# Key/value arithmetic by centred weights, gate logits transposed, in a graph and expert kernel on one core

## The chip, the cores and the metric

One Trainium2 core runs the whole program. The metric is the device time of one execution in microseconds; lower is better. TensorE is called PE below, VectorE DVE, ScalarE ACT, GpSimd POOL, and SyncE SP.

## The reference, cut to what matters

```python
# x: 6250 nodes x 256; src, dst: 206250 edges
xn = layernorm(x)
# graph part: four products of xn; for both directions of each edge
#   msgs = segment sums of relu(msg_in[rows] + msg_out[cols]);  h = relu(xn @ Wr + br + msgs @ Wo + bo)
# linear attention, 4 heads of 64:
q, k, v = (heads(xn @ w.T) for w in (wq, wk, wv))
k = (k - mean(k)) * rsqrt(var(k) + 1e-5) * ln_k_g + ln_k_b      # per head, over 64 features
v = (v - mean(v)) * rsqrt(var(v) + 1e-5) * ln_v_g + ln_v_b
kv = einsum('bhsd,bhse->bhde', k, v) / 6250                     # summed over all nodes
x = x + h + (q @ kv) @ wo.T + bo
# experts: gate logits, softmax over 8, first maximum, rank in the expert, capacity 977
logits = layernorm(x) @ gate_w + gate_b
x = x + y_of_the_chosen_expert * probability
```

## The kernel before, in words

Nodes lie as 125 partitions x 50 tiles. Stages run one after the other, each in a block of its own with a barrier behind it: `project` (products of xn, tables in DRAM), `edges`, `general` (a fallback that the data doesn't take), `nodes` (output projection and gate logits of each tile), `route` (softmax and slots), `experts`.

`edges` takes the edges in 101 windows of 4 chunks c = 0 to 3; a chunk is 4 streams of 128 edges. In each chunk POOL gathers the 4 streams' rows from DRAM into `gb` (L777), PE spreads the window's own rows into PSUM `p_bc` (L1080), DVE adds both (L851, two halves), ACT applies relu (L1012), PE sums the rows into `p_win` (L1094), and DVE counts mirrored edges (L860). PSUM `p_bc` has one buffer, so the spreading of chunk c + 1 waits for the addition of chunk c. A gather into chunk c's buffer waits for the sums and the count that read it in the window before. At the start of each window PE also carries the window sum over (L1101), and ACT evicts it (L1022). The order on each engine is that of `step`.

Into windows 0 to 49 the helper `gather_kv(t, c)` lays one node tile's part of the attention (keys and values, each 4 heads): c = 0, PE multiplies xn by `wkv` into `p_kv` (L1115); c = 1, DVE takes the 8 means and subtracts them into `cen` (L896 to L898), ACT squares `cen` (L1035); c = 2, DVE sums the squares (L901), ACT takes the root (L1038); c = 2.5, that is behind everything else of chunk 2, DVE divides (L905, L906); c = 3, DVE multiplies by the gains and adds the biases (L911, L913), PE multiplies values by keys for two pairs of heads (L1120); c = 0 of the next window, DVE adds the product to `kacc` (L919). On DVE a piece stands ahead of its chunk's addition L851. `fold` behind window 49 turns the sum into one matrix in `wkv`, for which ACT loads three matrices (L1043 to L1047); `use_kv` applies it in the later windows. In windows 2 to 33, and again after `fold`, `shifts` adds four comparisons (L880) for each window on DVE.

`nodes` is a pipeline over the tiles: transposes (L1512, L1522), output product (L1502), gate product into `p_g` (L1531), and the logits (L1460, DVE). `route` begins on DVE with 17 memsets and a maximum over the logits (L1611).

## Time and profile before

| | |
|---|---|
| median of 3 runs | 3165.32 us (3162.05 to 3166.07) |
| profiled execution, its own time | 3164.82 us |
| span of that profile | 3163.1 us |
| PE, DVE, ACT, POOL busy | 72%, 70%, 41%, 58% of the span |

The last instruction's chain of waits runs through `experts` alone, so it says nothing of `edges`. There the rows below show busy times by stretch, when windows begin (the evictions L1022), and what each engine did in a window.

### The profile page before, as it was taken

How to read it: one execution, taken by the hardware profiler on the slowest of the kernel's cores; microseconds unless marked ns; L12 is line 12 of the kernel's file. 1: busy time of each engine (PE TensorE's matmuls, PEld its weight loads, DVE VectorE, ACT ScalarE, POOL GpSimd, SP SyncE). 2: the span in 40 equal slices, each digit the busy share in tenths (PEclk: the TensorE clock that was granted, in tenths of full speed). 3: DMA queues.
4: the chain of work that ended last, by engine and by line, in shares of the span. 5: the costliest groups of instructions: out<-in, count | busy, mean ns of one | idle time of the engine just before them, and what ended most of it. 6: DMA issues, size and time to landing. Idle time of an engine off the chain costs nothing. (4 is left out here: it accounts for less than half of the span.)

```text
span 3163.1 us, 50163 instructions
## 1 busy us (share of the span) xinstructions
PE 2263.0 (72%) x12124; PEld 897.9 (28%) x12124; DVE 2200.0 (70%) x4346; ACT 1298.8 (41%) x1771; POOL 1841.4 (58%) x1971
## 2 busy tenths in 40 slices
PE   2994676766777776666666666666665894999997
PEld 1441111111111111111111111111111773666575
DVE  4785888989889878878778777766665565223222
ACT  1652444444444444434444444444443331333322
POOL 2533766666677766757777777777775342122322
PEclk7997766677676777768878888878887897999999
DMA  7657888888888888878898888988986763122420
GB/s 176 198 183 209 255 249 246 249 248 249 249 245 252 249 249 248 249 218 276 274 274 276 276 275 275 275 275 272 276 273 186 229 193 91 56 75 92 94 55 1
DMA packets 274887, 679.48 MB, mean 215 GB/s; under 512 B 75305, under 2 KB 112364, under 8 KB 274443
## 3 DMA queue, kind: packets, MB, share of 16 engines
q0 software_dynamic: 139360, 500.09, 52.5%
q1 hardware_dynamic: 116122, 172.42, 18.3%
q10 hardware_dynamic: 19336, 6.16, 0.8%
q8 instruction: 30, 0.49, 0.1%
q14 instruction: 39, 0.32, 0.0%
HBM read 593.03 MB, written 91.44 MB: 216 GB/s over the span
## 5 line engine op out<-in xcount | busy, mean ns | idle before, releaser
L777 POOL DMA_INDIRECT gb<-gtab,gidx x1616 | 1546.0, 957 | 628.4 <-issue 468.2
L1012 ACT ACTIVATE gb<-gb 128x1024 f32<-128x1024 f32 x808 | 853.9, 1057 | 1193.8 <-DVE gb L851 1161.2
L851 DVE TENSOR_TENSOR gb<-gb,p_bc 128x1024 f32<-128x1024 f32 x808 | 948.6, 1215 | 233.9 <-DMA gb<-gtab,gidx 219.3
L1080 PE MATMUL p_bc<-win,hotT 32*128 32x512 bf16 x4848 | 429.7, 467 | 633.4 <-DVE gb L851 606.2
L1094 PE MATMUL p_win<-gb,edge_hot 128*32 128x512 f32 x3232 | 619.2, 850 | 51.1 <-ACT gb L1012 47.7
L1080 PEld LDWEIGHTS p_bc<-win,hotT 32*128 32x128 bf16 x4848 | 99.7, 101 | 1090.5 <-DVE gb L851 946.7
L860 DVE SCALAR_TENSOR_TENSOR equal<-gb,p_op 128x512 bf16<-128x512 int16 x404 | 273.7, 677 | 0.0
L1765 POOL DMA_INDIRECT out<-y,slot_out x64 | 66.0, 1032 | 341.6 <-DVE y L1852 325.4
L1895 PE MATMUL p_y<-w,hT 128*128 128x256 f32 x1024 | 222.4, 379 | 0.7 <-ACT hT L1783 0.7
L1883 PE MATMUL p_hid<-tokT,w 128*128 128x512 f32 (+1 forms) x512 | 211.1, 573 | 0.9 <-DVE tokT L1821 0.9
L1895 PEld LDWEIGHTS p_y<-w,hT 128*128 128x128 f32 x1024 | 193.9, 190 | 27.5 <-ACT hT L1783 1.5
L568 PE MATMUL p_col<-w,xT 128*125 128x512 f32 x400 | 181.3, 596 | 0.0
L1101 PE MATMUL p_win<-wres,shift 128*128 128x512 f32 x200 | 172.0, 954 | 0.0
L880 DVE SCALAR_TENSOR_TENSOR same<-p_op,key_f 128x404 bf16<-128x404 f32 x256 | 147.5, 576 | 33.4 <-DVE same L880 32.8
L1094 PEld LDWEIGHTS p_win<-gb,edge_hot 128*32 128x32 f32 x3232 | 72.0, 123 | 301.8 <-ACT gb L1012 274.3
L1833 DVE TENSOR_TENSOR y<-p_y,b 128x256 f32<-128x256 f32 x64 | 27.2, 425 | 183.8 <-PE p_y L1895 183.8
L1783 ACT ACTIVATE hT<-p_hid,b1c 128x512 f32<-128x512 f32 (+1 forms) x128 | 84.0, 668 | 155.1 <-PE p_hid L1883 155.0
L1883 PEld LDWEIGHTS p_hid<-tokT,w 128*128 128x128 f32 x512 | 97.2, 190 | 110.7 <-issue 108.9
L1115 PE MATMUL p_kv<-wkv,edge_xc 128*125 128x512 f32 x200 | 102.2, 635 | 13.3 <-DMA lnb<-in_L_mix_ln_v_b 12.4
L1790 ACT ACTIVATE y<-y,gatec 128x256 f32<-128x256 f32 x64 | 32.5, 508 | 181.0 <-DVE y L1833 181.0
L1816 DVE COPY b1c<-b1T 128x8 f32<-128x8 f32 (+1 forms) x8 | 1.4, 171 | 149.0 <-ACT hT L1783 149.0
L1502 PE MATMUL p_h<-wo,mT 128*125 128x256 f32 x400 | 102.5, 400 | 3.0 <-ACT mT L1479 2.0
(253 smaller groups left out, 2339.8 us busy)
## 6 DMA issues: line engine op xcount, KB each, us to landing
win<-wtab SPq DMA_DIRECT2D x404, 96.0 KB
gb<-gtab,gidx POOLq DMA_INDIRECT x1616
msum<-wres SPq DMA_DIRECT2D x388, 64.0 KB
wtab<-ws SPq DMA_DIRECT2D x50, 336.0 KB
w<-in_L_ffn_w SPq DMA_DIRECT2D x16, 1024.0 KB, 6.9
rows<-relrows SPq DMA_DIRECT2D x404, 32.0 KB
gtab<-gs SPq DMA_DIRECT2D x50, 224.0 KB
nparts<-msum SPq DMA_DIRECT2D x50, 224.0 KB
```

The source lines that it names most:

```text
L568: last = nc.tensor.matmul(pt[0:P, s % 2, :], xT[:, s % 2, k, :], w[:, k, c * D:(c + 2) * D], start=(k == 0), stop=(k == 1))
L777: pool.indirect_dma_start(gb[:, c, s, :], None, tabs.gather, bass.IndirectOffsetOnAxis(gidx[:, b, s, c:c + 1], 0)).then_inc(s_g[c], 16)
L851: V.tensor_tensor(gb[:, c, u, 0:2 * D], gb[:, c, u, 0:2 * D], p_bc[:, u, :], ALU.add).then_inc(s_add, 1)
L860: V.scalar_tensor_tensor(equal[:, :, :], listed[:, c, :, :], 0.0, own_p[:, b, :, c:c + 1].to_broadcast([128, NS, NB]), ALU.add, ALU.is_equ ...
L880: V.scalar_tensor_tensor(same[:, 0:CUT], key_p, 0.0, key[:, bass.ds(off + (h * CUT + 1), CUT)], ALU.add, ALU.is_equal, accum_out=sacc[:, b ...
L1012: S.activation(gb[:, c, u, 0:2 * D], gb[:, c, u, 0:2 * D], ACT.Relu).then_inc(s_relu, 1)
L1080: last = T.matmul(p_bc[:, u, :], hotT[strip, b, c * 128:(c + 1) * 128], win[strip, b, k, :], start=(k == 0), stop=(k == 2))
L1094: last = T.matmul(p_win[u * W:(u + 1) * W, b, :], hot[:, b, u, c, :], gb[:, c, u, 0:2 * D], start=(c == 0), stop=final)
L1101: last = T.matmul(p_win[:, b, :], shift[:, :], wres[:, 1 - b, :], start=False, stop=not end)
L1502: last = nc.tensor.matmul(p_h[0:P, b, 0:D], mT[:, b, k, :], wo[:, k, :], start=(k == 0), stop=(k == 3))
L1883: last = nc.tensor.matmul(p_h[:, g % 4, 0:half.stop - half.start], w1[:, b, k, f * 128:(f + 1) * 128], tokT[:, k, half], start=(k == 0), s ...
L1895: last = nc.tensor.matmul(p_y[:, j % 2, 0:D], hT[:, f, j * 128:(j + 1) * 128], w2[:, b, f, :], start=(f == 0), stop=(f == F - 1))
```

## The change: what it does, and the diff

The mean over a head's 64 features is subtracted from the key and value weights once, in `centre()`, ahead of the windows, so `p_kv` is already centred: the steps L896 to L898 go, and ACT squares `p_kv`. Gains and biases leave the windows too (L911, L913 go). The division writes into `kvg`, whose 65th column per head stays 1. PE then makes 8 products for each tile in place of 2: keys with that column of ones (65 columns), by the values of each head and by ones, into 64 partitions each. `fold` works the gains and biases in, on sums. The loads of `wq` and `woT` move from ACT in `fold` to SP ahead of the windows; that of Wr stays, and is waited for in `use_kv`. In `nodes` the gate weights are stationary and 125 tokens moving, so the logits come as 8 partitions x 125; they are kept in `x_sb`. In `route` PE makes 50 transposes of them ahead of the maximum, which now reads PSUM.

```diff
--- before.py
+++ after.py
...
@@ -648,14 +647,18 @@
...
-        hs = sb(st, "hs", [128, 3, 8])
-        kacc = sb(st, "kacc", [128, D])
+        kvg = sb(st, "kvg", [128, 8, HD + 1])
+        hs = sb(st, "hs", [128, 2, 8])
+        kacc = sb(st, "kacc", [128, 2, 2, HD + 1])
...
@@ -743,9 +746,14 @@
...
-            for k, name in enumerate(("L0_mix_ln_k", "L0_mix_ln_v")):
-                sp.dma_start(lng[:, k, :], a[name + "_g"].unsqueeze(0).to_broadcast([128, HD])).then_inc(s_kw, 16)
-                sp.dma_start(lnb[:, k, :], a[name + "_b"].unsqueeze(0).to_broadcast([128, HD])).then_inc(s_kw, 16)
+            for k, name in enumerate(("_g", "_b")):
+                sp.dma_start(lnk[:, k, :], a["L0_mix_ln_k" + name].unsqueeze(0).to_broadcast([128, HD])
+                             ).then_inc(s_kw2, 16)
+                for h in range(2):
+                    sp.dma_start(lnv[h * HD:(h + 1) * HD, k:k + 1], a["L0_mix_ln_v" + name].unsqueeze(1)
+                                 ).then_inc(s_kw2, 16)
+            sp.dma_start(wq[:, :, :], a["L0_mix_wq"].rearrange("(k p) n -> p k n", p=128)).then_inc(s_kw2, 16)
+            sp.dma_start(wo[:, :, :], a["woT"].rearrange("(k p) n -> p k n", p=128)).then_inc(s_kw2, 16)
             sp.wait_ge(s_flag, 11)
             spread_out(key, tabs.key)
...
             V.memset(eps[:, :], EPS).then_inc(s_kc0, 1)
...
             V.memset(kvT[:, :, :], 0.0).then_inc(s_kc0, 1)
-            dve.wait_ge(s_kc0, 3)
+            V.memset(kvg[:, :, :], 1.0).then_inc(s_kc0, 1)
+            dve.wait_ge(s_kc0, 4)
...
@@ -884,50 +893,58 @@
...
+            def centre():
+                w8 = wkv[:, :, :].rearrange("p k (g d) -> p (k g) d", d=HD)
+                dve.wait_ge(s_kw, 16 * 2)
+                flink(V.tensor_reduce(wmean[:, :], w8, AXX, ALU.add))
+                flink(V.tensor_scalar_mul(wmean[:, :], wmean[:, :], 1.0 / HD))
+                flink(V.tensor_tensor(w8, w8, wmean[:, :].unsqueeze(2).to_broadcast([128, 16, HD]), ALU.subtract))
+
             def gather_kv(t, c):
...
-                if c == 1:
-                    dve.wait_ge(s_kp, t + 1)
-                    link(8 * t + 1, V.tensor_reduce(hs[0:P, 0, :], kv8, AXX, ALU.add))
-                    link(8 * t + 2, V.tensor_scalar_mul(hs[0:P, 0, :], hs[0:P, 0, :], 1.0 / HD))
-                    V.tensor_tensor(cen8, kv8, wide(hs[0:P, 0, :]), ALU.subtract).then_inc(s_kc, 1)
                 if c == 2:
                     dve.wait_ge(s_ksq, t + 1)
-                    link(8 * t + 4, V.tensor_reduce(hs[0:P, 1, :], sq[0:P, :].rearrange("p (g d) -> p g d", d=HD),
+                    link(3 * t + 1, V.tensor_reduce(hs[0:P, 0, :], sq[0:P, :].rearrange("p (g d) -> p g d", d=HD),
                                                     AXX, ALU.add))
                 if c == 2.5:
                     dve.wait_ge(s_kstd, t + 1)
-                    link(8 * t + 5, V.reciprocal(hs[0:P, 2, :], hs[0:P, 2, :]))
-                    link(8 * t + 6, V.tensor_tensor(kvg[0:P, :].rearrange("p (g d) -> p g d", d=HD), cen8,
-                                                    wide(hs[0:P, 2, :]), ALU.mult))
-                if c == 3:
-                    if not past(t, 1):
-                        dve.wait_ge(s_kw, 16 * 6)
-                    link(8 * t + 7, V.tensor_tensor(kv4, kv4, lng[0:P, :, :].unsqueeze(2).to_broadcast([P, 2, H, HD]),
-                                                    ALU.mult))
-                    V.tensor_tensor(kv4, kv4, lnb[0:P, :, :].unsqueeze(2).to_broadcast([P, 2, H, HD]),
-                                    ALU.add).then_inc(s_kc, 1)
+                    link(3 * t + 2, V.reciprocal(hs[0:P, 1, :], hs[0:P, 1, :]))
+                    V.tensor_tensor(kvg[0:P, :, 0:HD], kv8, hs[0:P, 1, :].unsqueeze(2).to_broadcast([P, 8, HD]),
+                                    ALU.mult).then_inc(s_kc, 1)
                 if c == 0 and past(t, 1):
                     dve.wait_ge(s_ks, t)
                     if past(t, 2):
                         dve.wait_ge(s_free, t - 1)
-                    V.tensor_tensor(kacc[:, :], kacc[:, :], p_kv[:, 0:D], ALU.add).then_inc(s_free, 1)
+                    V.tensor_tensor(kacc[:, :, :, :], kacc[:, :, :, :],
+                                    p_kv[:, 0:4 * (HD + 1)].rearrange("p (g k d) -> p g k d", g=2, k=2), ALU.add
+                                    ).then_inc(s_free, 1)
 
...
+                dve.wait_ge(s_kw2, 16 * 8)
+                gk, bk = (lnk[:, k, :].unsqueeze(1) for k in range(2))
+                V.tensor_tensor(kpart[:, :, 0, :], kacc[:, :, 0, 0:HD], gk.to_broadcast([128, 2, HD]), ALU.mult
+                                ).then_inc(s_kT, 1)
+                V.tensor_tensor(kpart[:, :, 1, :], kacc[:, :, 1, 0:HD], gk.to_broadcast([128, 2, HD]), ALU.mult
+                                ).then_inc(s_kT, 1)
+                dve.wait_ge(s_kT, 2)
                 for hp in range(2):
...
+                    V.scalar_tensor_tensor(kpart[:, hp, 0, :], lnk[:, 1, :], kacc[:, hp, 0, HD:HD + 1],
+                                           kpart[:, hp, 0, :], ALU.mult, ALU.add).then_inc(s_kT, 1)
+                V.scalar_tensor_tensor(kpart[:, :, 1, :], bk.to_broadcast([128, 2, HD]), float(N), kpart[:, :, 1, :],
+                                       ALU.mult, ALU.add).then_inc(s_kT, 1)
+                dve.wait_ge(s_kT, 5)
+                V.tensor_scalar(kpart[:, :, 0, :], kpart[:, :, 0, :], lnv[:, 0:1], 1.0 / N, ALU.mult, ALU.mult
+                                ).then_inc(s_kT, 1)
+                V.tensor_scalar(kpart[:, :, 1, :], kpart[:, :, 1, :], lnv[:, 1:2], 1.0 / N, ALU.mult, ALU.mult
+                                ).then_inc(s_kT, 1)
+                dve.wait_ge(s_kT, 7)
+                for h in range(2):
+                    r = slice(h * HD, (h + 1) * HD)
+                    V.tensor_tensor(kvT[r, :, r], kpart[r, :, 0, :], kpart[r, :, 1, :], ALU.add).then_inc(s_kT, 1)
                 dve.wait_ge(s_fold, 1)
...
+            centre()
...
@@ -1031,21 +1049,19 @@
...
                 if c == 1:
-                    act.wait_ge(s_kc, 8 * t + 3)
-                    S.activation(sq[0:P, :], cen[0:P, :], ACT.Square).then_inc(s_ksq, 1)
+                    act.wait_ge(s_kp, t + 1)
+                    if past(t, 1):
+                        act.wait_ge(s_kc, 3 * t - 2)
+                    S.activation(sq[0:P, :], p_kv[0:P, :], ACT.Square).then_inc(s_ksq, 1)
...
                 act.wait_ge(s_free, TT)
-                act.dma_start(kvg[:, :].rearrange("p (k n) -> p k n", k=2),
-                              a["L0_mix_wq"].rearrange("(k p) n -> p k n", p=128)).then_inc(s_kw2, 16)
-                act.dma_start(sq[:, :].rearrange("p (k n) -> p k n", k=2),
-                              a["woT"].rearrange("(k p) n -> p k n", p=128)).then_inc(s_kw2, 16)
                 act.dma_start(wkv[:, :, 0:D], a["L0_gnn_Wr"].rearrange("(k p) n -> p k n", p=128)
-                              ).then_inc(s_kw2, 16)
+                              ).then_inc(s_kw, 16)
...
             def gather_kv(t, c):
...
-                        pe.wait_ge(s_kw, 16 * 6)
+                        pe.wait_ge(s_flag, 14)
...
                 if c == 3:
-                    pe.wait_ge(s_kc, 8 * t + 8)
-                    for hp in range(2):
-                        last = T.matmul(p_kv[:, hp * 128:(hp + 1) * 128], kvg[0:P, D + hp * 128:D + (hp + 1) * 128],
-                                        kvg[0:P, hp * 128:(hp + 1) * 128], start=True, stop=True)
+                    pe.wait_ge(s_kc, 3 * t + 3)
+                    for k in range(2):
+                        for g in range(H):
+                            at = (2 * (g // 2) + k) * (HD + 1)
+                            stat = ix.ones[0:P, 0:HD] if k else kvg[0:P, H + g, 0:HD]
+                            last = T.matmul(p_kv[(g % 2) * HD:(g % 2 + 1) * HD, at:at + HD + 1], stat, kvg[0:P, g, :],
+                                            start=True, stop=True)
                     last.then_inc(s_ks, 1)
...
-                pe.wait_ge(s_kT, 4)
-                pe.wait_ge(s_kw2, 16 * 3)
+                pe.wait_ge(s_kT, 9)
...
             def use_kv(j, c):
                 if c == 0:
+                    pe.wait_ge(s_kw, 16 * 3)
...
@@ -1457,8 +1477,9 @@
...
                     dve.wait_ge(s_gate, s - 2)
-                    nc.vector.tensor_tensor(logits[0:P, bass.ds(s - 3, 1), :], p_g[0:P, 1 - b:2 - b, 0:NE],
-                                            bg[0:P, :].unsqueeze(1), ALU.add).then_inc(s_lg, 1)
+                    dve.wait_ge(s_xb, s - 2)
+                    nc.vector.tensor_scalar(x_sb[0:NE, bass.ds(s - 3, 1), 0:P], p_g[0:NE, 1 - b:2 - b, 0:P],
+                                            bg[:, :], None, ALU.add).then_inc(s_lg, 1)
...
@@ -1528,13 +1549,13 @@
...
                     for k in range(2):
-                        last = nc.tensor.matmul(p_g[0:P, b, 0:NE], x2T[:, b, k, :], gw[:, k, :],
+                        last = nc.tensor.matmul(p_g[0:NE, b, 0:P], gw[:, k, :], x2T[:, b, k, :],
                                                 start=(k == 0), stop=(k == 1))
                     last.then_inc(s_gate, 1)
...
@@ -1584,6 +1607,9 @@
...
+            for t in range(TT):
+                last = nc.tensor.transpose(p_lg[0:P, t * NE:(t + 1) * NE], x_sb[0:NE, t, 0:P], ident[0:NE, 0:NE])
+            last.then_inc(s_lg, 1)
...
-            lg, pr, ht, bf, tm = (x[0:P, :, :] for x in (logits, probs, hot, before, tmp))
+            lg, pr, ht, bf, tm = (x[0:P, :, :] for x in
+                                  (p_lg[:, 0:TT * NE].rearrange("p (t e) -> p t e", e=NE), probs, hot, before, tmp))
...
+            dve.wait_ge(s_lg, 1)
...
```

## Rows read from the trace of the kernel before

**Rows 1.** By stretch: us; PE, PEld, DVE, ACT, POOL busy; clock; DMA share; GB/s.

```profile
502.31:1056.78 554.47, 389.87 (x2250) 99.30 (x2250) 498.15 (x952) 248.44 (x302) 385.87 (x400) 0.70 0.83 248
1056.78:1387.39 330.61, 227.10 (x1358) 57.44 (x1350) 266.45 (x451) 149.07 (x182) 230.20 (x240) 0.73 0.84 250
...
2099.52:2401.38 301.86, 198.26 (x1290) 46.82 (x1290) 205.34 (x346) 138.26 (x151) 228.58 (x241) 0.80 0.89 273
```

**Rows 2.** Timeline of ACT: evictions of windows 0, 48, 52 and 96.

```profile
324.95 0.59 ACT L1022 COPY wres<-p_win 128x512 f32<-128x512 f32 x1
...
1387.39 0.57 ACT L1022 COPY wres<-p_win 128x512 f32<-128x512 f32 x1
...
1477.87 0.57 ACT L1022 COPY wres<-p_win 128x512 f32<-128x512 f32 x1
...
2361.54 0.57 ACT L1022 COPY wres<-p_win 128x512 f32<-128x512 f32 x1
```

**Rows 3.** The page's costliest groups, POOL's gathers; and one in the timeline.

```profile
L777 POOL DMA_INDIRECT gb<-gtab,gidx x1616 | 1546.0, 957 | 628.4 <-issue 468.2
...
1161.99 0.95 POOL L777 DMA_INDIRECT gb<-gtab,gidx  x1 [0.30 <-issue]
```

**Rows 4.** Groups of instructions by line: two of the five that go.

```profile
L913 DVE TENSOR_TENSOR kvg<-kvg,lnb 125x512 f32<-125x512 f32 x50 | 34.6, 692 | 1.7
...
L896 DVE TENSOR_REDUCE hs<-p_kv 125x8 f32<-125x512 f32 x50 | 34.5, 690 | 53.5 <-PE p_kv L1115 53.5
```

**Rows 5.** Timeline of window 35 to 36 in order: chunks 3, 0 and 1.

```profile
1152.91 2.34 DVE L851 TENSOR_TENSOR gb<-gb,p_bc 128x1024 f32<-128x1024 f32 x2
1153.05 1.23 PE L1120 MATMUL p_kv<-kvg 125*128 125x128 f32 x4 [1.25 <-DVE kvg L913]
...
1155.31 1.47 PE L1080 MATMUL p_bc<-win,hotT 32*128 32x512 bf16 x12 [1.04 <-DVE gb L851]
...
1156.81 2.35 DVE L851 TENSOR_TENSOR gb<-gb,p_bc 128x1024 f32<-128x1024 f32 x2 [0.47 <-PE p_bc L1080]
...
1160.44 2.32 PE L1115 MATMUL p_kv<-wkv,edge_xc 128*125 128x512 f32 x4
...
1162.69 0.82 PE L1080 MATMUL p_bc<-win,hotT 32*128 32x512 bf16 x12
...
1164.34 2.34 DVE L851 TENSOR_TENSOR gb<-gb,p_bc 128x1024 f32<-128x1024 f32 x2
```

**Rows 6.** Timeline of PE: the values-by-keys product a window later; pairs in `route`.

```profile
1175.74 0.71 PE L1120 MATMUL p_kv<-kvg 125*128 125x128 f32 x4 [0.50 <-DVE kvg L913]
...
2658.94 2.31 PEld L1593 LDWEIGHTS p_list<-x_sb 125*128 125x128 f32 x20 [0.61 <-DVE x_sb L1654]
2658.94 2.50 PE L1593 MATMUL p_list<-x_sb 125*128 125x128 f32 x20 [0.42 <-DVE x_sb L1654]
```

**Rows 7.** Timeline of the fold.

```profile
1398.79 1.00 DVE L927 TENSOR_SCALAR kvT<-kacc 64x64 f32<-64x64 f32 x4
...
1405.95 2.04 PE L1128 MATMUL p_kv<-sq,kvT 128*128 128x256 f32 x4 [9.28 <-DMA wkv<-in_L_gnn_Wr]
```

**Rows 8.** Timeline of the first window, start of the key/value product.

```profile
295.55 3.78 PE L1115 MATMUL p_kv<-wkv,edge_xc 128*125 128x512 f32 x4 [12.44 <-DMA lnb<-in_L_mix_ln_v_b]
```

**Rows 9.** Timeline of `nodes`, PE: the gate product, and transposes of 125 columns.

```profile
2550.70 0.50 PE L1531 MATMUL p_g<-gw,x2T 128*125 128x8 f32 x4
...
2552.86 0.59 PE L1512 MATMUL p_mT<-ident,nparts 125*128 125x125 f32 x4
```

**Rows 10.** Head of `route`: busy times of a stretch, and the timeline.

```profile
2638.00:2642.00 4.00, 0.00 (x0) 0.00 (x0) 3.83 (x12) 0.00 (x0) 0.00 (x0) 0.50 0.00 0
...
2632.19 0.06 DVE L1608 MEMSET rank<- 128x1 f32 x1 [1.32 <-PEq L1331]
...
2634.34 0.57 DVE L1611 TENSOR_REDUCE col<-logits 125x50 f32<-125x400 f32 x1
...
2651.48 7.04 PE L1593 MATMUL p_list<-x_sb 125*128 125x128 f32 x40 [8.53 <-DVE x_sb L1654]
```

More of the change, by code:

```diff
@@ L98, in graph_moe_kernel @@
             general(nc, sem, sb, ps, tabs, msum, ident, upper, pcol, ix)
-        logits = sb(ctx, "logits", [128, TT, NE])
         slots = Slots()
@@ L105, in graph_moe_kernel @@
         ex = Expert(a, sem, sb, ctx)
-        nodes(nc, a, ex, sem, sb, ps, msum, ntab, ident, x_sb, keep, logits, out)
-        route(nc, sem, sb, ps, upper, x_sb, keep, logits, slots)
+        nodes(nc, a, ex, sem, sb, ps, msum, ntab, ident, x_sb, keep, out)
+        route(nc, sem, sb, ps, ident, upper, x_sb, keep, slots)
         experts(nc, ex, sem, sb, ps, ntab, ident, keep, slots, out)
@@ L650, in edges @@
         wkv = sb(st, "wkv", [128, 2, 2 * D])
-        lng = sb(st, "lng", [128, 2, HD])
-        lnb = sb(st, "lnb", [128, 2, HD])
+        lnk = sb(st, "lnk", [128, 2, HD])
+        lnv = sb(st, "lnv", [128, 2])
+        wq = sb(st, "wq", [128, 2, D])
+        wo = sb(st, "woT", [128, 2, D])
         xc = sb(st, "edge_xc", [128, 2, P])
-        cen = sb(st, "cen", [128, 2 * D])
+        wmean = sb(st, "wmean", [128, 16])
         sq = sb(st, "sq", [128, 2 * D])
-        kvg = sb(st, "kvg", [128, 2 * D])
-        hs = sb(st, "hs", [128, 3, 8])
-        kacc = sb(st, "kacc", [128, D])
+        kvg = sb(st, "kvg", [128, 8, HD + 1])
+        hs = sb(st, "hs", [128, 2, 8])
+        kacc = sb(st, "kacc", [128, 2, 2, HD + 1])
+        kpart = sb(st, "kpart", [128, 2, 2, HD])
+        mid = sb(st, "kv_mid", [128, 2 * D])
         kvT = sb(st, "kvT", [128, 2, 128])
@@ L815, in _ @@
             V.memset(eps[:, :], EPS).then_inc(s_kc0, 1)
-            V.memset(kacc[:, :], 0.0).then_inc(s_kc0, 1)
+            V.memset(kacc[:, :, :, :], 0.0).then_inc(s_kc0, 1)
             V.memset(kvT[:, :, :], 0.0).then_inc(s_kc0, 1)
-            dve.wait_ge(s_kc0, 3)
+            V.memset(kvg[:, :, :], 1.0).then_inc(s_kc0, 1)
+            dve.wait_ge(s_kc0, 4)
             dve.sem_inc(s_pair, 1)
@@ L923, in fold @@
                 dve.wait_ge(s_free, TT)
-                for hp in range(2):
-                    for h in range(2):
-                        r = slice(h * HD, (h + 1) * HD)
-                        V.tensor_scalar_mul(kvT[r, hp, r], kacc[r, hp * 128 + h * HD:hp * 128 + (h + 1) * HD],
-                                            1.0 / N).then_inc(s_kT, 1)
+                dve.wait_ge(s_kw2, 16 * 8)
[5 more added lines that the diff above has]
+                dve.wait_ge(s_kT, 2)
+                for hp in range(2):
+                    V.scalar_tensor_tensor(kpart[:, hp, 0, :], lnk[:, 1, :], kacc[:, hp, 0, HD:HD + 1],
[11 more added lines that the diff above has]
+                    V.tensor_tensor(kvT[r, :, r], kpart[r, :, 0, :], kpart[r, :, 1, :], ALU.add).then_inc(s_kT, 1)
                 dve.wait_ge(s_fold, 1)
-                V.tensor_copy(cen[:, :], p_kv[:, :]).then_inc(s_free, 1)
+                V.tensor_copy(mid[:, :], p_kv[:, :]).then_inc(s_free, 1)
                 dve.wait_ge(s_fold, 2)
@@ L1033, in gather_kv @@
                 if c == 1:
[L1034 to L1035 removed]
+                    act.wait_ge(s_kp, t + 1)
+                    if past(t, 1):
+                        act.wait_ge(s_kc, 3 * t - 2)
+                    S.activation(sq[0:P, :], p_kv[0:P, :], ACT.Square).then_inc(s_ksq, 1)
                 if c == 2:
[L1037 to L1038 removed]
+                    act.wait_ge(s_kc, 3 * t + 1)
+                    S.activation(hs[0:P, 1, :], hs[0:P, 0, :], ACT.Sqrt, bias=eps[0:P, :],
                                  scale=1.0 / HD).then_inc(s_kstd, 1)
@@ L1133, in fold @@
                     for k in range(2):
-                        last = T.matmul(p_kv[:, m * D:(m + 1) * D], kvg[:, k * D + m * 128:k * D + (m + 1) * 128],
-                                        cen[:, k * D:(k + 1) * D], start=(k == 0), stop=(k == 1))
+                        last = T.matmul(p_kv[:, m * D:(m + 1) * D], wq[:, k, m * 128:(m + 1) * 128],
+                                        mid[:, k * D:(k + 1) * D], start=(k == 0), stop=(k == 1))
                 last.then_inc(s_fold, 1)
@@ L1327, in pipeline, with nodes @@
         step(s, s % slots)
-def nodes(nc, a, ex, sem, sb, ps, msum, ntab, ident, x_sb, keep, logits, out):
+def nodes(nc, a, ex, sem, sb, ps, msum, ntab, ident, x_sb, keep, out):
     with ExitStack() as st:
@@ L1534, in _, with route @@
             pipeline(pe, step, TT, -1, TT + 1, 2, 4)
-def route(nc, sem, sb, ps, upper, x_sb, keep, logits, slots):
+def route(nc, sem, sb, ps, ident, upper, x_sb, keep, slots):
     PARTS = 5
@@ L1563, in route @@
         p_list = ps(st, "p_list", [128, 512])
+        p_lg = ps(st, "p_lg", [128, 512])
+        s_lg = sem("r_lg")
         s_c = sem("r_chain")
```

15 lines of the change are left out of this document (5 added, 10 removed).

## The prediction, written before the changed kernel was run

> **What bounds the kernel now.** The page's chain that ended last names `experts` alone, a stage that the change leaves as it is, so I read the busy times by stretch first. They show no engine full in the windows that carry `gather_kv`: DVE is busy 498.15 of 554.47 us where the comparisons of `shifts` run beside it and 266.45 of 330.61 us where they don't, PE 70%, POOL 70%, DMA 0.83 [rows 1]. Then I read when windows begin. Windows 0 to 48 take (1387.39 - 324.95) / 48 = 22.13 us each, windows 52 to 95 take (2361.54 - 1477.87) / 44 = 20.08 [rows 2]. The reader is to see two things. The second figure is POOL's own: 16 gathers of 0.957 us with 0.30 us between two make 20.1 us [rows 3]. And the first figure hardly changes with the comparisons: 25 windows in 554.47 us are 22.18 each, the 15 without them 22.04 [rows 1], so it isn't DVE's sum of work that sets it but a circle: addition (DVE), spreading of the next chunk (PE), next addition, with key/value steps of DVE standing in it.
>
> The timeline shows where [rows 5]. In chunk 1 the spreading ends at 1162.69 + 0.82 = 1163.51, but the addition starts at 1164.34, behind L896 to L898. In chunk 3 the addition starts at 1152.91, directly behind L911 and L913, while the spreading for it is long done. So 0.8 us and two operations of 0.69 us [rows 4], 1.4 us, lie on the circle; the rest of the removed work is beside PE's product.
>
> **The windows, part by part.** Removed from DVE in each window: four operations of 0.69 us and a small one, at least 2.76 us [rows 4]. What this frees on the circle is 0.8 in chunk 1 and 1.4 in chunk 3: 22.04 - 2.2 = 19.8 us. In chunk 2 nothing goes: the addition still waits for ACT's square and L901, and the square still stands behind ACT's relu and eviction; that it reads PSUM instead of SBUF I take at nothing (L896 reads PSUM and takes what its SBUF-reading neighbours take, 0.69 [rows 4]). ACT's new wait on the product is always met by then.
>
> Where the comparisons run, DVE's sum counts too: 498.15 / 25 = 19.93 busy and 2.25 idle per window [rows 1]; less 2.76 that is at most 19.4 us. So in both stretches POOL's 20.1 ends last. That is the next limit, and 2.0 us a window is all that can be had.
>
> Added on PE: 8 products for 2. Each product shows as two instructions, so 4 pairs of load and multiply become 16, half as wide on both sides (64 columns loaded, 65 streamed). The 4 took 1.23 us at the half clock and 0.71 at the full one [rows 5, 6]. Bounds for the 16: by columns, they are 8 of the wide ones, 1.4 us full and 2.5 half; if a narrow pair costs as much as a wide one, 16 x 2.50 / 20 = 2.0 us full [rows 6] and 16 x 1.23 / 4 = 4.9 half. Cover: they begin with the addition of chunk 3 and PE is next wanted for the spreading, 1155.31 - 1153.05 = 2.26 us later [rows 5]. So nothing at the full clock, 0.2 to 2.6 us at the half. The granted clock of 0.73 [rows 1] means that about half of the time is at 1.2 GHz, so between 0.1 and 1.4 us per window, in the 15 windows without comparisons; elsewhere DVE's four comparisons stand before the next addition and cover it. I take the end by columns, which is the nearest shape: 19.9, still under POOL.
>
> What stands behind these products on PE are the spreading of the next chunk, and behind that the sums that free POOL's buffers; DVE waits for them with L919, which now stands close behind.
>
> Two limits of 19.9 and 20.1 us that hand buffers to each other won't run at the larger without loss, since additions stand unevenly, 3.9 and 7.5 us apart [rows 5]. In the second half only one of them is near. I take 20.4, bounds 20.1 and 21.2 (POOL idle for one gather less than 1 us more per window). Windows 0 to 48: 48 x (20.4 - 22.13) = **-83 us**, bounds -98 and -45.
>
> A rule of the Trainium skill speaks against this step. [rows 6] show 20 loads of 2.31 us in all lying under 20 multiplies of 2.50 us, that is loads and multiplies overlap though all use the same rows of the array. The Trainium skill (TensorE: Matmul & The Clock Gate, section Part 3: Packing small matmuls) says that a weight load overlaps running matmuls only when its row group differs; the trace doesn't agree here. By it each narrow pair would be a load plus a multiply, and the 16 would lie at the upper bound; that is the second rival below.
>
> **The fold.** PE's first product waits until 1405.95 for the third of three loads, though DVE began the matrix at 1398.79 [rows 7]. After: nine DVE operations of about 0.25 us (four took 1.00 us, rows of 64 [rows 7]) and four waits of 0.1, ready at about 1401.6; the loads are there since the start. The remaining load (Wr) is now first in ACT's queue and runs under two products. **-4 us**, bounds -5 and 0.
>
> **The start.** DVE now waits for both halves of `wkv`, then reduces and subtracts 1024 columns ahead of the first addition: 2 x 1.2 us (two operations of 1024 columns take 2.34 [rows 5]) and 0.2. PE's first product started at 295.55 behind all six loads [rows 8]; `wkv` landed at the latest then. Starting between 294 and 298, and with 1.6 us of DVE work gone behind it, it comes to **+2 us**, with the memset of `kvg` (half a us); bounds -1 and +4. SP's six more loads, 0.5 MB among them, stand behind the first two windows' own and ahead of the key table, which is wanted a window later: nothing.
>
> **`nodes`.** Four gate instructions took 0.50 us; four of 125 streamed columns take 0.59 [rows 9], and their loads shrink from 125 columns to 8. PE is the busy engine here, so between -0.1 and +0.1 us a tile: **0**, bounds -5 and +5. The logits' DVE operation grows from 8 to 125 columns, about 0.1 us, beside PE's work.
>
> **`route`.** 50 transposes stand ahead of the first maximum, which started at 2634.34; the stage began about 2632.2 [rows 10]. PE's clock there is half (0.50, [rows 10]), and rises only after some 5 us of the 40 pairs at 2651.48. Those 40 took 7.04 us, 20 at full clock 2.50 [rows 6, 10]; 50 on the same path take 7.04 + 1.2 = 8.3. So the maximum starts at 2640.6: **+6 us**, bounds +4 (all at full clock) and +11 (all at half). All of it is on the path, for nothing else runs there.
>
> Sum on the profiled span: 3163.1 - 83 - 4 + 2 + 0 + 6 = 3084. The median stands 2.2 us over the span, so **3086 us**.
>
> **The rivals.**
> (1) Forecast: windows at POOL's pace, 20.1 to 20.8 us: 3069 to 3106. For it: the second half does run at that pace, with more DMA traffic per us (0.89 [rows 1]). Chance 0.63.
> (2) The narrow products and unevenness hold windows at 20.8 to 21.6, say 21.2: 3086 + 48 x 0.8 = 3124. For it: half clock in half of the windows and no cover beyond 2.26 us; by the skill's rule on loads it would be this one. Against: the overlap in [rows 6]. Chance 0.18.
> (3) The freed time is taken by the next wait and windows stay at 22.1: the change doesn't do what it removes work for, 3165 + 4 = 3169. It would need a limit that isn't in the rows, such as gathers landing late; against it, DMA carries 275 GB/s later and 250 here [rows 1]. Chance 0.05.
> (4) Slower: the 16 pairs each keep PE for half a us at the half clock, as narrow outputs into halves of the partitions might, 8 us in all. Then the 15 windows without comparisons take 19.8 + 5.7 = 25.5 and the others about 22.5: 15 x 3.4 + 33 x 0.4 = +64, with +4 from the rest 3233. It decides from about 0.4 us per pair, where the wide ones take 0.31 [rows 5]; nothing in the rows makes a narrow pair dearer than a wide one. Chance 0.06.
> (5) Better than the forecast: POOL's pace without loss, clock higher because PE idles less, `nodes` shorter: 3055 to 3069. Chance 0.08.
>
> **How the numbers follow.** A measurement of this kernel can tell about 0.2%, 6 us. Faster by more: 0.63 + 0.18 + 0.08 = 0.89; within: 0.05; slower: 0.06. The range reaches from 3062 to 3122, which takes in (1), the upper part of (5) and about half of (2), and leaves out some 0.2.
>
> **What would show it.** Evictions L1022 of windows 0 to 48 at 20.4 us apart (22.1: rival 3; 21.2: rival 2); POOL's busy share of the first half at 75% or more instead of 70; additions of chunks 1 and 3 starting where the spreading or the division ends; the 16 products taking under 2.5 us, and PE's wait for the addition behind them still there; L1128 about 4 us sooner behind the last window; the maximum of `route` 8 us behind the stage's start. I would be wrong most if the products took over 4 us, or if DVE came to wait for gathers in the first half more than in the second.

## The result, and the profile after

| | before | after |
|---|---|---|
| median (runs) | 3164.57 us (3162.05 to 3166.07, 4 runs) | 3063.07 us (3062.07 to 3064.11, 4 runs) |
| profiled execution, its span | 3163.1 us | 3062.3 us |
| ratio to before, 95% interval | 1 | 0.968 (0.9663 to 0.9697) |

The changed kernel is 3.2% faster, 101.5 us by the medians. The forecast was 3086. The two spans differ by 100.8 us. I cut each at the same events: the evictions of windows 0, 48, 49 and 100, the first DVE instruction of `route` and the first gather of `experts`.

| stretch | before | after | difference | predicted |
|---|---|---|---|---|
| to window 0's eviction | 324.95 | 323.33 | -1.6 | +2 |
| windows 0 to 48 | 1062.44 | 959.72 | -102.7 | -83 |
| window 48 to 49, the fold | 34.52 | 27.90 | -6.6 | -4 |
| windows 49 to 100 | 1016.74 | 1015.57 | -1.2 | 0 |
| window 100 to `route` | 193.54 | 194.38 | +0.8 | 0 |
| `route` | 38.73 | 47.29 | +8.6 | +6 |
| `experts` | 492.2 | 494.1 | +1.9 | 0 |

The evictions of windows 0, 48, 49 and 100, from ACT's timeline of the changed kernel (start us, us, engine, line; the line is now L1040; before, [rows 2]):

```profile
323.33 0.59 ACT L1040 COPY wres<-p_win 128x512 f32<-128x512 f32 x1
...
1283.05 0.57 ACT L1040 COPY wres<-p_win 128x512 f32<-128x512 f32 x1
...
1310.95 0.57 ACT L1040 COPY wres<-p_win 128x512 f32<-128x512 f32 x1
...
2326.52 0.59 ACT L1040 COPY wres<-p_win 128x512 f32<-128x512 f32 x1 [4.72 <-PE p_win L1120]
```

Windows 0 to 48 take (1283.05 - 323.33) / 48 = 19.99 us each. What kind of bound that is, three views of the changed kernel show. Busy times by stretch (columns as in [rows 1]):

```profile
480.00:962.00 482.00, 317.44 (x2460) 84.69 (x2452) 414.87 (x795) 238.23 (x289) 364.62 (x386) 0.86 0.90 275
1000.00:1240.00 240.00, 158.86 (x1224) 43.15 (x1224) 179.75 (x301) 118.90 (x144) 181.45 (x192) 0.84 0.90 275
```

The page's costliest groups, first three:

```profile
L785 POOL DMA_INDIRECT gb<-gtab,gidx x1616 | 1532.9, 949 | 529.1 <-issue 468.6
L1030 ACT ACTIVATE gb<-gb 128x1024 f32<-128x1024 f32 x808 | 853.9, 1057 | 1083.8 <-DVE gb L860 1051.8
L860 DVE TENSOR_TENSOR gb<-gb,p_bc 128x1024 f32<-128x1024 f32 x808 | 949.5, 1216 | 320.4 <-DMA gb<-gtab,gidx 299.3
```

And the waits of POOL and of DVE from 1000 to 1240 us (us in total, times, longest):

```profile
POOL gb L785 <- issue: 57.4, 188, 0.3
POOL gb L785 <- PE p_win L1110: 1.2, 4, 0.3
...
DVE gb L860 <- DMA gb<-gtab,gidx: 44.0, 28, 3.4
```

The reader is to see that POOL never stops: 192 gathers in 240 us are 1.25 us each, and all that stands between two of them is 0.3 us of issue. POOL's busy share is still only 181.45 / 240 = 76%. In the kernel before, the same stretch of POOL had waits of up to 1.4 us for buffers that PE hadn't freed:

```profile
POOL gb L777 <- issue: 52.4, 155, 2.0
POOL gb L777 <- PE p_win L1094: 20.9, 20, 1.4
```

Now DVE waits for gathers instead, 44.0 us in 28 times. The granted clock rose beside it, from 0.72 to 0.84 in this stretch of 240 us.

The narrow products, in PE's timeline of the changed kernel (before, [rows 5 and 6]). The first four rows are at the half clock (0.50 from 1290.34 to 1291.48), the last two, of another window, at the full one (1.00 from 609.23 to 609.91):

```profile
1290.34 0.51 PEld L1139 LDWEIGHTS p_kv<-kvg 125*64 125x64 f32 x8 [1.67 <-DVE kvg L912]
1290.34 0.70 PE L1139 MATMUL p_kv<-kvg 125*64 125x65 f32 x8
1290.73 0.56 PEld L1139 LDWEIGHTS p_kv<-kvg,ones_sq 125*64 125x64 f32 x8
1290.83 0.65 PE L1139 MATMUL p_kv<-kvg,ones_sq 125*64 125x65 f32 x8
...
609.23 0.45 PE L1139 MATMUL p_kv<-kvg 125*64 125x65 f32 x8
609.51 0.40 PE L1139 MATMUL p_kv<-kvg,ones_sq 125*64 125x65 f32 x8
```

At the half clock the 16 pairs are over at 1290.83 + 0.65 = 1291.48, after 1.14 us: 0.071 us a pair, where a wide one took 1.23 / 4 = 0.31 [rows 5]. At the full clock they take 609.51 + 0.40 - 609.23 = 0.68 us: 0.043 a pair, where a wide one took 0.71 / 4 = 0.18, or 0.125 in a row of 20 [rows 6].

The head of `route`, timeline of the changed kernel (before, [rows 10]):

```profile
2520.87 10.63 PE L1611 MATMUL p_lg<-ident,x_sb 8*125 8x8 f32 x50 [2.46 <-PEq L1350]
2531.61 0.57 DVE L1639 TENSOR_REDUCE col<-p_lg 125x50 f32<-125x400 f32 x1 [8.60 <-PE p_lg L1611]
...
2568.19 0.99 POOL L1783 DMA_INDIRECT keep<-ntab,slot_row  x1 [46.97 <-POOLq L1564]
```

and the busy times of its first 12 us:

```profile
2520.00:2532.00 12.00, 10.63 (x50) 10.57 (x50) 1.43 (x18) 1.28 (x1) 0.37 (x2) 0.50 0.01 1
```

The 50 transposes take 10.63 us, all at the clock of 0.50, and the maximum, 10.7 us behind the stage's start (2520.90), waits for the last. The first gather of `experts` at 2568.19 ends the stage.

### The profile page after: what moved, and what is told of

It is laid out like the page before. It is cut to its first block and busy times, and to the rows that moved or that the text cites. A ratio compares the mean times of both kernels' runs of the same rounds, so it can differ in the third digit from the quotient of the medians.

```text
span 3062.3 us, 51094 instructions
## 1 busy us (share of the span) xinstructions
PE 2173.7 (71%) x12774; PEld 880.5 (29%) x12774; DVE 2074.3 (68%) x4105; ACT 1294.6 (42%) x1771; POOL 1827.8 (60%) x1971
## 5 line engine op out<-in xcount | busy, mean ns | idle before, releaser
L1096 PE MATMUL p_bc<-win,hotT 32*128 32x512 bf16 x4848 | 405.1, 444 | 632.8 <-DVE gb L860 606.7
L1110 PE MATMUL p_win<-gb,edge_hot 128*32 128x512 f32 x3232 | 562.2, 776 | 68.2 <-ACT gb L1030 64.0
L1117 PE MATMUL p_win<-wres,shift 128*128 128x512 f32 x200 | 145.8, 818 | 0.0
```

The source lines that it names most:

```text
L1096: last = T.matmul(p_bc[:, u, :], hotT[strip, b, c * 128:(c + 1) * 128], win[strip, b, k, :], start=(k == 0), stop=(k == 2))
L1110: last = T.matmul(p_win[u * W:(u + 1) * W, b, :], hot[:, b, u, c, :], gb[:, c, u, 0:2 * D], start=(c == 0), stop=final)
L1117: last = T.matmul(p_win[:, b, :], shift[:, :], wres[:, 1 - b, :], start=False, stop=not end)
```

## The experiments

The question they had to settle: the windows gained 20 us more than predicted. Was it the circle through DVE's addition and PE's spreading that had come out shorter, or had POOL's issue taken over, and with how much room under it? Then the smaller terms: products, fold and logits.

### The two parts of the windows' change, each alone

First the centred weights alone:

```diff
-                if c == 1:
-                    link(8 * t + 1, V.tensor_reduce(hs[0:P, 0, :], kv8, AXX, ALU.add))
-                    link(8 * t + 2, V.tensor_scalar_mul(hs[0:P, 0, :], hs[0:P, 0, :], 1.0 / HD))
-                    V.tensor_tensor(cen8, kv8, wide(hs[0:P, 0, :]), ALU.subtract).then_inc(s_kc, 1)
-                    S.activation(sq[0:P, :], cen[0:P, :], ACT.Square).then_inc(s_ksq, 1)
+                    S.activation(sq[0:P, :], p_kv[0:P, :], ACT.Square).then_inc(s_ksq, 1)
+            centre()
             windows(dve, step, gather_kv, fold, use_kv, (part, shifts))
  (cut to what matters; gains, biases, products, loads and logits stay as before)
```

> The kernel before with the centred weights alone: the means leave chunk 3, while the gains and the biases stay there and the logits stay as they were. My account, a circle of work through DVE and PE that sets the windows' pace: the circle of 22.1 us loses the 0.8 us of the mean's part, and 49 windows give about 40 us; 3120 to 3130 in all, the windows 0 to 48 in about 1025 (before 1062, changed kernel 960). If instead the gathers of POOL set the pace once DVE has lost a little, the windows go straight to about 20 us and the time to about 3065 to 3080. If the gain comes only with products of two short halves, nothing comes: 3165.

Measured: 3103.7 us (3101.67 to 3106.6, 4 runs), ratio 0.9799 (0.9783 to 0.9816). Windows 0 to 48: 1000.92 us, 20.85 each, 1.28 less than before where I had 0.8. Then the gains and biases alone, with the narrow products and the early loads:

```diff
  against the changed kernel:
-            centre()
+                if c == 1:
+                    the mean's reduce, scaling and subtraction (L896 to L898 of before), into kv_mid
  (in words, cut to what matters; square and division read kv_mid in SBUF, where the changed kernel's read
   p_kv in PSUM; the gate product, the logits and the routing are those of the kernel before)
```

> The other half of the windows' change alone: the gains go into the folded weights and the biases into the additional column, with the 8 narrow product pairs and the earlier loads of the two weights, while the means are still worked out and subtracted in chunk 3; the logits stay as they were. By the circle the windows lose the 1.4 us of the gains and biases: 20.6 to 20.7 us each, about -68, and -6 in the fold: about 3091. If POOL's gathers were the only bound after this, 3065 to 3070. If the two parts add up, this one and the centred weights alone together should give the -102.7 us that the windows gained; if one cap is shared, together they give more than that.

Measured: 3064.97 us (3063.39 to 3068.29, 4 runs), ratio 0.9676 (0.966 to 0.9692). Windows: 971.80, 20.25 each, 1.88 less than before where I had 1.4; fold 29.16. Both missed, on the same side. Both kernels keep the logits of before, so the second one's time must be held against the 3054.8 us of the changed kernel with these logits (below), and not against 3063.07. Alone the two parts bring 1.28 and 1.88 us a window, together 2.14: they run into one limit, and each is worth more than the work that stood on the circle. PE's timeline shows why for the first. Here are its carry (`shift`), key/value product and spreading, ahead of the addition of chunk 1, in the kernel before:

```profile
1158.57 2.08 PE L1101 MATMUL p_win<-wres,shift 128*128 128x512 f32 x2
1160.44 2.32 PE L1115 MATMUL p_kv<-wkv,edge_xc 128*125 128x512 f32 x4
```

and with the centred weights alone:

```profile
1216.53 1.13 PE L1104 MATMUL p_win<-wres,shift 128*128 128x512 f32 x2
1217.49 1.88 PE L1118 MATMUL p_kv<-wkv,edge_xc 128*125 128x512 f32 x4
```

The carry and the product on the circle take 3.0 us in this window instead of 4.4. The granted clock over these two is 0.67 before (1158.57 to 1162.70) and 1.00 here (1216.53 to 1219.30). This is one window of each kernel, and the difference is half as large in the mean. PE's groups over the 14 windows 34 to 47, in the kernel before (1079.23 to 1387.39) and with the centred weights alone (1038.27 to 1325.92), busy us and mean ns:

```profile
L1115 PE MATMUL p_kv<-wkv,edge_xc 128*125 128x512 f32 x56 | 28.8, 640 | 0.0
L1101 PE MATMUL p_win<-wres,shift 128*128 128x512 f32 x28 | 23.7, 938 | 0.0
...
L1118 PE MATMUL p_kv<-wkv,edge_xc 128*125 128x512 f32 x56 | 26.3, 593 | 0.0
L1104 PE MATMUL p_win<-wres,shift 128*128 128x512 f32 x28 | 16.8, 683 | 0.0
```

That is (28.8 + 23.7) / 14 = 3.75 us a window against 3.08, 0.7 us less. In these 14 windows the kernel gained 22.01 - 20.55 = 1.46 us each, and 0.8 + 0.7 = 1.5. PE runs the same instructions in both kernels, and the clock stood higher while it ran them: the mean of a carry matmul fell from 938 to 683 ns, though the clock of the whole stretch rose only from 0.73 to 0.76. Why it rose is argued, since no run forced it by itself. From 1000 to 1240 us it is 0.72 before, 0.77 here, 0.81 with the gains alone and 0.84 in the changed kernel, while PE's busy share didn't rise (69%, 69%, 68%, 66%). The added products are a rival cause for a part of it: doubling them raises it again, to 0.89 (below).

### Is POOL's issue the limit?

A useless memset ahead of each chunk's four gathers, in the changed kernel and in the kernel before:

```diff
  pool.sem_inc(s_turn)
+ nc.gpsimd.memset(idle[:, :], 0.0).then_inc(s_idle, 1)
  for s in range(NS):
      pool.indirect_dma_start(gb[:, c, s, :], ...)
```

> The changed kernel with one useless memset more on POOL (128 x 128, 0.19 us by the rows) ahead of each chunk's four gathers, all 101 windows, on a scratch tile. Theory A, POOL's issue sets the pace in both halves: each memset shows in full, 0.2 us with no gap to 0.5 us with a gap of 0.3, so 0.8 to 2.0 us a window and 80 to 200 us in all: 3143 to 3265. Theory B, another circle sets it and POOL has time left: under 0.3 us a window, under 30 in all. Theory C, the landing of gathers sets it: the same as B.

> The same memsets in the kernel before. There POOL waited about 2.1 us a window in windows 0 to 48 (22.1 us against 20.0), and nothing like it in the second half. Theory A: the second half pays in full as in the changed kernel, 0.8 to 2.0 us a window, the first half little, 0 to 0.5; 40 to 125 us in all, and windows 0 to 48 at 22.1 to 22.6 us. Theory B: nothing in either half, under 10 us.

Measured in the changed kernel: 3097.68 us (3094.88 to 3099.72, 4 runs), ratio 0.9787 (0.9771 to 0.9804). Windows 0 to 48 972.89 (+13.2), windows 49 to 100 1033.09 (+17.5). In the kernel before: 3183.95 us (3181.75 to 3185.62, 4 runs), ratio 1.0059 (1.0043 to 1.0076); windows 0 to 48 1061.24 (-1.2), windows 49 to 100 1036.16 (+19.4). POOL's timeline of the changed kernel with the memsets:

```profile
1045.57 0.23 POOL L788 MEMSET idle<- 128x128 f32 x1
1045.97 0.95 POOL L790 DMA_INDIRECT gb<-gtab,gidx  x1 [0.17 <-POOL idle L788]
1047.22 0.95 POOL L790 DMA_INDIRECT gb<-gtab,gidx  x1 [0.30 <-issue]
...
1050.66 0.23 POOL L788 MEMSET idle<- 128x128 f32 x1
```

Four gathers and a memset recur after 5.09 us, where four gathers took 5.00. A memset of 0.23 us costs only 0.09, for it stands where a gap of 0.30 was and leaves 0.17 behind it. So the sizes lie far below the 0.8 us a window and more that theory A had, in both kernels, and the 0.28 of the changed kernel's first half even lies under the 0.3 that I had allowed theory B. It is the pattern that decides, and it is theory A's: 4 x 0.09 = 0.36 us a window, of which 0.34 show in the second half and 0.28 in the first half of the changed kernel, and nothing in the first half of the kernel before. DVE's work and the bytes are the same, so a circle elsewhere would have hidden the memset, and so would the landing of the gathers. POOL's issue sets the windows' pace now.

How much room lies under it? Two of the 16 gathers left out, and with them part of the sums:

```diff
- for s in range(NS):
+ for s in range(1 if c > 1 and past(i, 2) else 0, NS):
```

> The changed kernel with two of a window's 16 gathers left out from window 2 on (chunks 2 and 3, first strip; the buffers keep the last sums there), which leaves out part of the sums; the kernel's way for lists that don't fit its fast path then runs behind everything, so only the windows are to be read. Theory A (POOL's issue): POOL needs 17.5 us a window, and windows 1 to 48 fall to the next limit, between 17.7 us (additions as close as they stand where nothing is waited for) and 19.8 (the circle of my prediction). Theory B (a circle of 19.8 to 20 sets it already): 19.8 or more.

Measured, windows alone: 0 to 48 in 915.55 us, 19.07 each; 49 to 100 in 890.51, 17.46 each. The second half still goes at POOL's pace, 14 x 1.25 = 17.5. The first half has found its next limit: 19.3 where the comparisons run, 18.5 in the mean of the last 15 windows. DVE's additions in one of these (timeline):

```profile
1138.62 2.34 DVE L861 TENSOR_TENSOR gb<-gb,p_bc 128x1024 f32<-128x1024 f32 x2
...
1143.38 2.35 DVE L861 TENSOR_TENSOR gb<-gb,p_bc 128x1024 f32<-128x1024 f32 x2 [1.81 <-PE p_bc L1097]
...
1156.62 2.34 DVE L861 TENSOR_TENSOR gb<-gb,p_bc 128x1024 f32<-128x1024 f32 x2
```

A window recurs after 1156.62 - 1138.62 = 18.0 us, and chunk 1's addition comes 4.76 us after chunk 0's, which is 7.53 in [rows 5]. Of these 2.8 us 0.8 are the means; the other 2.0 are PE's, from chunk 0's addition to the end of chunk 1's spreading. The circle is thus at 18.0 to 18.5 us, not at the 19.8 that I took.

An earlier try at the same question moved two of the 16 to SyncE:

```diff
- for s in range(NS):                       # POOL
+ for s in range(1 if c > 1 else 0, NS):
+ for c in (2, 3): sp.dma_start(gb[:, c, 0, :], tabs.gather[0:128, :])
```

> The changed kernel, in which POOL fetches 14 blocks of rows per window instead of 16: for two of them (chunks 2 and 3, first strip) SyncE reads 128 neighbouring rows of the same table, so the same bytes move and the sums are over other rows; that part of the computation is changed. Theory A, POOL's issue sets the windows' pace in the changed kernel (192 gathers in 240 us, back to back): POOL then needs 17.5 us a window and both halves of the windows come under 20.0, down to the circle through additions and spreading, which I put at 19.0 to 19.8: 20 to 100 us less in all, 2965 to 3045. Theory B, the circle of 19.8 us of my prediction sets it and POOL is only close: 10 us less at most, 3053 or more. Theory C, the landing of the gathers (DMA share 0.90) sets it: nothing, 3063, for the bytes are the same.

It tells nothing of POOL: SyncE issued its two reads behind its waits for stores, they came late, and the windows took 25.44 us each. (The times of the whole run, 39559 us here and 38864 with two gathers left out, are those of the way for lists that don't fit, and are no comparison.) DVE's wait from 1000 to 1240 us:

```profile
DVE gb L873 <- DMA gb<-gtab: 63.9, 9, 8.0
```

### What DVE and PE have left

One useless operation ahead of chunk 3's addition, two in chunk 1, and the eight products issued twice:

```diff
+ if c == 3: V.tensor_tensor(mid, wkv[0], wkv[0], add)          # one
+ if c == 1: the same, twice                                    # two
- for k in range(2):       # products
+ for k in (0, 1, 0, 1):
```

> The changed kernel with one useless DVE operation more, 125 x 512 and 0.69 us, ahead of the addition of chunk 3 in windows 0 to 48; it reads and writes scratch. Theory A (POOL's issue): DVE waits for gathers anyway, so the operation lies in that wait: 0 to 5 us more, 3063 to 3068. Theory B (the circle of 19.8): 0.5 us a window, about 20 to 25 more, 3083 to 3088.

> The changed kernel with two useless DVE operations more, 1.4 us, in chunk 1 of windows 0 to 48, which wait for nothing of PE. Where the means stayed in chunk 1 (1.6 us and a wait for PE's product), the windows took 20.25 us against 19.99. Theory A (POOL's issue, whose slack against DVE is what DVE waits for gathers): 0 to 8 us more, 3063 to 3071, less than the 12 that the means cost. If it was DVE's work and not the wait for the product that cost the 0.26 us, 10 to 13 more: 3073 to 3076. Theory B (the circle): up to 43 more in the windows with comparisons.

> The changed kernel with the 8 narrow products of each window issued twice (the second time with the same operands and the same place, so the result is the same). They took 1.14 us at the full clock; twice, 2.3 us at the full and some 3.5 to 4 at the half clock. If they lie under DVE's addition of chunk 3 as I assumed (cover 2.26 us) and POOL sets the pace: 0 to 10 us more, 3063 to 3073. If narrow products were near the path, as my second rival had it, at least their own time: 49 x 1.1 = 54 more, 3117.

| added in windows 0 to 48 | median, us | ratio (95%) | us a window |
|---|---|---|---|
| nothing | 3063.07 | 0.968 (0.9663 to 0.9697) | 19.99 |
| 0.69 us of DVE in chunk 3 | 3066.94 | 0.9688 (0.9672 to 0.9704) | 20.06 |
| 1.4 us of DVE in chunk 1 | 3081.09 | 0.9736 (0.972 to 0.9752) | 20.29 |
| 8 products more on PE | 3065.74 | 0.9686 (0.967 to 0.9702) | 20.03 |

One operation costs next to nothing, as theory A has it. Two cost 18.0 us in all, 14.4 of them in these windows, which is more than I expected under A (8 at most, 13 if DVE's work counts). It isn't time lost in DVE's order: POOL still waits nowhere longer than 0.3 us, but its gathers are longer. POOL's gathers from 330 to 1280 us in the changed kernel, with one operation, with two, and in the run with the gains alone (busy us, mean ns):

```profile
L785 POOL DMA_INDIRECT gb<-gtab,gidx x759 | 719.3, 948 | 231.4 <-issue 224.4 <-PE p_win L1110 7.0
L785 POOL DMA_INDIRECT gb<-gtab,gidx x756 | 721.0, 954 | 230.5 <-issue 223.5 <-PE p_win L1112 7.0
L785 POOL DMA_INDIRECT gb<-gtab,gidx x747 | 723.2, 968 | 227.8 <-issue 210.1 <-PE p_win L1113 17.7
L786 POOL DMA_INDIRECT gb<-gtab,gidx x748 | 720.8, 964 | 229.9 <-issue 208.0 <-PE p_win L1115 21.9
```

Sixteen gathers are thus 0.10, 0.32 and 0.26 us longer than in the changed kernel, and a window is 0.07, 0.30 and 0.26 us longer. The timeline shows which gathers they are, first with two operations, then with the gains alone, then in the changed kernel:

```profile
1213.13 0.69 DVE L906 TENSOR_TENSOR kv_mid<-wkv 125x512 f32<-125x512 f32 x1
1213.22 1.42 POOL L785 DMA_INDIRECT gb<-gtab,gidx  x1 [0.30 <-issue]
...
508.23 0.69 DVE L920 TENSOR_TENSOR kvg<-kv_mid,hs 125x512 f32<-125x512 f32 x1
508.36 1.38 POOL L786 DMA_INDIRECT gb<-gtab,gidx  x1 [0.30 <-issue]
...
1028.09 0.69 DVE L912 TENSOR_TENSOR kvg<-p_kv,hs 125x512 f32<-125x512 f32 x1
1028.29 0.95 POOL L785 DMA_INDIRECT gb<-gtab,gidx  x1 [0.30 <-issue]
```

A gather that begins while DVE runs one of these operations with both inputs in SBUF takes up to 1.46 us instead of 0.95. L920 and L912 are the same division, once out of SBUF and once out of PSUM: of 43 gathers that begin during L920, 42 take over 1.0 us; of 32 that begin during L912, none does. So the 0.26 us of the run with the gains alone go with the division's reading from SBUF, not with the wait for PE's product and not with the length of DVE's work; and the change has an advantage that the prediction didn't see, which counts once POOL sets the pace. The two operations do use up DVE's room where the comparisons run: from 480 to 960 us DVE waits for no gather any more.

The doubled products don't show. 32 pairs take 1.16 us at the full clock (1051.51 to 1052.67) and 2.0 us at the half one (1011.89 to 1013.90), both under the 2.34 of the addition. The expectation above takes 1.14 us for the full clock, which is the half. The second rival falls by this run, and with these products the clock reads 0.89 from 1000 to 1240 us, the highest of all runs, without the windows getting shorter.

### The fold

```diff
- sp.dma_start(wq ...); sp.dma_start(wo ...)      # start
+ act.dma_start(wq ...); act.dma_start(wo ...)    # fold, ahead of Wr
```

> The changed kernel with two of the fold's weight loads back behind the windows, in ACT's queue ahead of Wr, as before. If the early loads are what shortens the fold's way to its first product, the stretch from window 48's eviction to window 49's, 27.9 us now and 34.5 before, goes to 32 to 34 and the time to 3067 to 3070. If it was the shorter wait of the drained buffers behind the faster windows instead, the stretch stays at 28 and the time at 3063.

Measured: 3070.81 us (3067.24 to 3072.68, 4 runs), ratio 0.9699 (0.9683 to 0.9715); window 48 to 49 in 33.69 us. The first product of the fold in PE's timeline, in this run and then in the changed kernel (before, [rows 7]):

```profile
1301.66 2.05 PE L1147 MATMUL p_kv<-woT,kvT 128*128 128x256 f32 x4 [9.50 <-DMA woT<-in_woT]
```

```profile
1295.69 2.07 PE L1146 MATMUL p_kv<-woT,kvT 128*128 128x256 f32 x4 [4.21 <-DVE kvT L945]
```

Of the 6.6 us that the fold gained, 5.8 are the early loads. The stretch varies by itself, from 27.9 to 29.2 us in the runs that have the early loads, so this is good to about 1 us.

### The logits

```diff
  # changed kernel, with nodes' gate product, logits and routing of before
- x_sb[0:NE, t, 0:P] = p_g + bg;  50 transposes ahead of the maximum
+ logits[0:P, t, :]  = p_g + bg;  maximum over logits
```

> The changed kernel with the logits, the nodes' products for them and the routing of the kernel before; the windows stay changed. By the rows, the routing stage of 47.3 us goes back to 38.7, the rest stays: 3063 less 8 to 11, about 3053. If the experts' stage, which was 1.9 us longer, hangs on the logits' form too, it gives these back and the time is about 3052; if the longer stage had only moved a wait, it stays at 3063.

> The kernel before with the logits' change alone (gate weights as the stationary operand and 50 transposes ahead of the softmax). By the rows the 50 transposes at the clock of 0.50 take 10.6 us where the maximum was 10.7 us after the stage's start and 2.2 before: +8 to +10, 3173 to 3175. If the narrower products in the nodes' stage gave something back there, less: about 3168.

Measured: undone, 3054.8 us (3053.14 to 3060.1, 4 runs), ratio 0.964 (0.9624 to 0.9656); alone, 3175.96 us (3171.99 to 3179.57, 10 runs), ratio 1.0026 (1.0017 to 1.0036). From `route`'s first DVE instruction to the first gather of `experts` it is 38.74 us undone and 47.3 alone, as 38.73 and 47.29 in the kernels before and after. So this half of the change costs 8.6 us, on either side of it the same, and `route` pays for all of it. Undone it makes the fastest of these kernels: 8 us less than the changed one.

## Why the prediction was right, and where its terms were off

The direction, the next limit and the range held; the forecast of 3086 was 23 us too high. The time lies 1 us above the low end of the range, in the fifth rival's span (3055 to 3069, POOL's pace without loss and a higher clock), which I gave 0.08. That rival describes the result better than my forecast does, and that the range held is in part luck.

- **The windows, pace.** Right that POOL's gathers end last once DVE's work is gone, shown by the memsets in both kernels. The sign that I had set against myself stayed away: DVE waits for gathers for 44.0 of 240 us in the first half, and for 147.4 of 700 us (1500 to 2200) in the second.
- **The windows, size: the term that was off.** I took two limits, 19.9 and 20.1 us, that "hand buffers to each other" and so lose 0.3 us a window. The second is there (19.99 measured, with gathers of 0.949 us where I took 0.957 from the kernel before, where some that begin during L911 and L913 are longer). The first was mis-sized: with 14 gathers the circle shows at 18.0 to 18.5 us and DVE's limit under the comparisons at 19.3. I had subtracted DVE's operations, 2.2 us, from a window timed at a clock of 0.73, and so kept PE's share of the circle at that clock. The circle is some 1.3 us shorter than this. The carry and the product, 3.75 us a window before and 3.06 in the changed kernel (the 14 windows without comparisons), are 0.7 of that. The rest fits the sums and the spreadings that stand beside them, which are shorter too (6.5 to 5.4 and 4.5 to 4.1 us a window), but how much of these lies on the circle isn't shown. With 0.7 us or more of room, nothing is lost to unevenness: 48 x (20.4 - 19.99) = 20 us, the whole of the term's error, of which 0.1 us a window is the gathers.
- **The comparisons.** "At most 19.4 us" by DVE's sum less 2.76 was right: 19.3 with 14 gathers.
- **The narrow products.** Not by columns, as I took them: 0.68 us at the full clock against my 1.4 and 1.14 us at the half clock against my 2.5, less than half of it in both. Why a narrow pair costs so little isn't shown. They are hidden even at twice the number. The rule of the Trainium skill (TensorE: Matmul & The Clock Gate, section Part 3: Packing small matmuls), that a weight load overlaps multiplies only if its row group differs, the trace contradicts here too: at the half clock 16 loads of 0.51 + 0.56 = 1.07 us and 16 multiplies of 0.70 + 0.65 = 1.35 us, all on the same 125 rows, are over in 1.14 us. The same section also lets a load go ahead when it targets the background weight buffer, which would fit; no run here tells the two apart.
- **The fold.** -6.6 for -4. The matrix was ready at 1295.6 and the product started at 1295.69, 12.6 us behind the last eviction where it was 18.6; the loads' part is shown by the run with them late (5.8).
- **The start.** -1.6 for +2. DVE waited for `wkv` until 295.05, within my 294 to 298, and PE's first product started 2.2 us later than before. But window 0's eviction falls between 320.6 and 325.7 us in the runs of this study (SyncE's reads, 327.7, aside), with no order by kernel, so the term can't be read to 2 us.
- **`nodes`.** +0.8 for 0. From window 100's eviction to `route` it is 193.5 us before and 194.4 after, 195.5 with the logits undone and 197.5 with them alone: no gain, and a difference under 4 us can't be told from the others.
- **`route`.** +8.6 for +6. I let the clock rise after some 5 us, as in the 40 pairs; the 50 transposes stayed at 0.50 to the end, the upper bound's case (10.6 us and 0.21 us each).
- **`experts`.** +1.9, which I hadn't. The stage took 497.8 us with the logits undone, 492.2 before and 494.1 after: it varies by that much in runs that leave it alone (491.8 with the products doubled).
- **Rivals.** The second (products and unevenness, 3124) is refuted by the doubled products. The third and the fourth have nothing left in the rows: windows went down to POOL's pace, with 275 GB/s moved, and a narrow pair costs 0.07 us at the half clock, where the fourth needed 0.4.

## What to carry to other kernels

An engine at 76% busy can be the bound: look whether its instructions stand back to back with a constant gap, and test it with a small useless instruction in both kernels, which must show in one and not in the other. Look what a useless instruction does to its neighbours before you read its cost as lost room: two on DVE made the gathers of another engine longer. When work is cut out of a circle that TensorE is part of, price TensorE's part at both clocks, since it may not stay at the clock at which the circle was timed; read a burst's clock in its own rows before you call its time that of the full clock; and take a loss between two limits only if the lower one has been priced this way. Two halves of a change deserve a run each: here one half held all of the gain, and the other cost 8 us.
